# The first head's output product moved to between the first two pieces of the projection, in TensorE's step

## The edit

`project_out(b, g, 0)`, which adds the first head of unit n - 2 into the output product, is issued after piece 0 of the projection rather than after piece 3. It keeps its waits. `project_out(b, g, 1)` stays at the end of the step, and no other engine's program changes.

```diff
                 proj(b, g, x, 0)
+                project_out(b, g, 0)
                 proj(b, g, x, 1)
                 weigh_values(b, g, 0)
                 proj(b, g, x, 2)
                 weigh_values(b, g, 1)
                 proj(b, g, x, 3)
-                project_out(b, g, 0)
                 project_out(b, g, 1)
```

## The program it belongs to

```python
xn = layernorm(x)
qkv = xn @ Wqkv_w.T + Wqkv_b                    # q 16x128, k 8x128, v 4x256
p = softmax(q1 @ k1) - lam * softmax(q2 @ k2)   # causal, 8 heads
o = p @ v                                       # 256 wide per head
o = o * rsqrt(mean(o * o) + EPS) * subln_w * (1.0 - LAMBDA_INIT)
s = o.reshape(B, S, 2048) @ out_w.T + out_b     # the output product
f = sum over the top 2 experts of routes * (silu(xn @ gate) * (xn @ up)) @ down + bias
x + s * silu(f)
```

## Where the time went without the edit

| what | before |
|---|---|
| time, median of 3 (lowest to highest) | 767.67 us (766.36 to 771.31) |
| the profiled execution: its time, its span | 763.09 us, 761.3 us |
| TensorE busy, share of the span | 638.1 us, 84% |
| VectorE busy | 506.5 us, 67% |
| ScalarE busy | 457.7 us, 60% |
| GpSimd busy | 192.6 us, 25% |
| mean granted TensorE clock | 0.949 |

### One profiled run, no edit

The page is one execution under the profiler, slowest core; times in us unless marked ns, Lnnn a source line. Parts: engine busy times, 40 slices in busy tenths (PEclk is TensorE's granted clock), DMA queues, the critical chain, the costliest instruction groups (busy, mean ns, idle before and its releaser), DMA issues.

```text
span 761.3 us, 17689 instructions
## 1 busy us (share of the span) xinstructions
PE 638.1 (84%) x5397; PEld 498.8 (66%) x5398; DVE 506.5 (67%) x1186; ACT 457.7 (60%) x1347; POOL 192.6 (25%) x170
## 2 busy tenths in 40 slices
PE   0758878979889999989999998468999999999940
PEld 0546757868778888879898887343566666666630
DVE  4478966978869888869889899436544444444425
ACT  2578777558769889878989898426332323232302
POOL 1011112117883111112121211140232323222330
PEclk9988989899999999999999999778999999999995
DMA  9615465646796573753845754965987868787647
GB/s 312 214 22 118 122 123 110 118 105 143 165 224 132 99 174 73 145 131 78 168 105 92 182 105 112 262 157 113 169 142 116 168 111 164 114 157 121 112 63 227
DMA packets 245488, 105.89 MB, mean 139 GB/s; under 512 B 222529, under 2 KB 236097, under 8 KB 245409
## 3 DMA queue, kind: packets, MB, share of 16 engines
q1 hardware_dynamic: 234704, 83.87, 52.8%
q0 software_dynamic: 7488, 10.27, 7.7%
q10 hardware_dynamic: 3216, 10.77, 4.0%
HBM read 33.62 MB, written 16.69 MB: 66 GB/s over the span
## 4 chain that ended last, share of the span: by engine, by line
PE 40%; issue 18%; DMA 12%; DVE 11%; ACT 9%; POOL 7%; SPq 3%; ACTq 0%; DVEq 0%; POOLq 0%
PE PS L739 13%; PE PS L740 13%; PE PS L741 13%; DMA WK<-WK 7%; POOL xrow_dram L643 3%; POOL rm L690 2%; POOL WK L669 2%; DVE WK L1300 2%; SPq L425 2%; DMA y_dram<-WK 1%; DVE mx L1429 1%; ACT WK L1076 1%; DVE WK L1447 1%; ACT WK L1090 1%; DMA XTB<-GU 1%
## 5 line engine op out<-in xcount | busy, mean ns | idle before, releaser
L739 PE MATMUL PS<-WK 128*128 128x128 f16 (+1 forms) x448 | 119.4, 266 | 40.4 <-DMA WK<-WK 22.9
L739 PE MATMUL PS<-W,WK 128*128 128x256 f16 (+1 forms) x451 | 124.2, 275 | 15.6 <-DMA WK<-WK 15.6
L739 PE MATMUL PS<-XTB,W 128*128 128x256 f16 x384 | 106.6, 278 | 23.8 <-DMA XTB<-GU 20.9
L740 PE MATMUL PS<-W,WK 128*128 128x256 f16 (+1 forms) x451 | 124.0, 275 | 0.0
L741 PE MATMUL PS<-W,WK 128*128 128x256 f16 (+1 forms) x451 | 123.9, 275 | 0.0
L740 PE MATMUL PS<-WK 128*128 128x128 f16 (+1 forms) x448 | 119.6, 267 | 0.0
L741 PE MATMUL PS<-WK 128*128 128x128 f16 (+1 forms) x448 | 119.5, 267 | 0.0
L1023 ACT ACTIVATE WK<-PS,qkb 128x256 f16<-128x256 f32 x192 | 81.1, 486 | 50.9 <-PE PS L741 50.2
L740 PE MATMUL PS<-XTB,W 128*128 128x256 f16 x384 | 106.4, 277 | 0.0
L741 PE MATMUL PS<-XTB,W 128*128 128x256 f16 x384 | 106.2, 277 | 0.0
L729 POOL DMA_INDIRECT y_dram<-WK x39 | 61.0, 1563 | 174.1 <-DVE WK L1622 85.2
(11 more groups left out here) (188 smaller groups left out, 1488.8 us busy)
## 6 DMA issues: line engine op xcount, KB each, us to landing
stage<-in_wgu SPq DMA_DIRECT2D x16, 704.0 KB, 5.1
WK<-WK SPq DMA_TRANSPOSE x206, 3.1
GU<-in_wqkv ACTq DMA_DIRECT2D x3, 1024.0 KB, 12.4
stage<-in_wd ACTq DMA_DIRECT2D x4, 768.0 KB, 4.8
W<-in_wd ACTq DMA_DIRECT2D x4, 768.0 KB, 7.2
y_dram<-fb_s SPq DMA_DIRECT2D x17, 128.0 KB, 4.3
s_dram<-WK SPq DMA_DIRECT2D x8, 256.0 KB, 3.3
WK<-s_dram SPq DMA_DIRECT2D x4, 512.0 KB, 5.0
```

The lines of the kernel that those rows point to most:

```text
L739: nc.tensor.matmul(o, ah, bh, start=first, stop=False, **kw)
L740: nc.tensor.matmul(o, al_, bh, start=False, stop=False, **kw)
```

## Measured

Run time went up by 24.2%.

| what | before | after |
|---|---|---|
| time, median of 4 | 767.72 us (766.36 to 771.31) | 954.07 us (952.63 to 954.93) |
| ratio | | 1.2425 (95% interval 1.2385 to 1.2466) |
| the profiled execution: its time, its span | 763.09 us, 761.3 us | 952.63 us, 950.9 us |
| TensorE busy | 638.1 us | 691.2 us |
| VectorE, ScalarE, GpSimd busy | 506.5, 457.7, 192.6 us | 507.8, 455.5, 191.7 us |

What follows compares the result with a forecast made beforehand. The prediction took TensorE to bound the attention steps. It added 4.6 us in each of 29 steps, 133 us, less about 12 us for the early ones, to 767.7 us: 889 us, range 850 to 930.

Steps and rivals of the forecast that it cites:

- the direction: Whole kernel: the change makes it slower by over 1%, chance 0.95.
- the loop: Attention step, second piece's eviction through next transposes, landing, product and second piece: 17.3 us against 12.7 now.
- the size: Whole kernel: 121 us added to 767.7, for 889 us.
- TensorE is the limit: Attention steps: TensorE's matmuls run back to back, and a step takes about 12.7 us.
- the operand is late: First head's product at its new place: its transpose lands at 388.7, so TensorE stands for 2.9 us.
- The granted clock: New gaps in TensorE's work: a lower clock could add to the forecast; no time given.
- the ten early steps: Early steps among n = 2 to 30: already waiting in other places, they may absorb some of the 4.6 us.
- Every step taken as the ordinary step: Steps n = 2 to 30: each of 29 takes 4.6 us more, with a 3.0 us landing, 133 us.
- 12 us taken off for the early steps: Ten early steps: about 12 us off the 133 us, for delay absorbed in waits already there.
- The drain taken as free: Behind the steps n = 2 to 30: no time added, and the expert stage stays as it is.

## Review

### Why the direction and the loop were right and the size was wrong

The main cause of the 186 us is shown. The first head's product reads a tile that a DMA transpose brings, and at its new place, between the first and the second of the four pieces of the projection, it comes before that transpose has landed. TensorE, in order, stands still for 3.7 us and more in each step (82.1 us in 20 waits between 264 and 658 us). With everything at its new place but an operand that is there at once, a slice of the output weights, the kernel took 799.5 us instead of 954.1: the wait, with the lower clock that it brings, is worth 155 us. Of the other 32 us, 16 came from a wait that the same product meets in every fourth step, for VectorE to read the sum of the sequence before: with it taken away as well the kernel took 783.3 us. The last 17 are the place itself. The three parts were measured one after the other, each with the later ones absent; in the changed kernel the two waits overlap.

- **TensorE is the limit, and the operand is late: right.** The forecast read a stall of 2.9 us from the old schedule (second piece at 385.78, landing at 388.7). It came out at 3.81 us in a step of ordinary landing, because the first piece now ends earlier against the transposes. That did not matter in itself: the step is set by the loop, not by the stall.

- **The delay closes into a loop through ScalarE's eviction of the second piece: right.** The forecast put it together as eviction to the next group of transposes, third transpose, landing, product, second piece: 17.3 us. From the eviction at 529.47 to the next group at 538.03 are 8.56 us, as they were before (387.30 to 395.87, 8.57), and from a group to the product 6.02 us (519.17 to 525.19) against 5.9 reckoned. Two steps of the changed kernel kept their clock at 1.00, and they took 17.4 and 17.3 us (300.44 to 317.85, 635.03 to 652.30). With the gap filled by 26 idle matmuls, and the clock at 1.00, ordinary steps took 17.4 us. The Trainium skill, page "TensorE: Matmul & The Clock Gate", section "Architectural detail: the array is 16× 32×32, not 1× 128×128", says that TensorE may pull weight loads ahead of running matmuls while ScalarE and VectorE are strictly in order. The trace agrees that no more than that is to be had: no matmul of the second piece ran in the 3.81 us ahead of the waiting product, though its operands were there.

- **The granted clock: left out of the sum, and this is the step that failed.** The forecast named a lower clock in the new gaps but gave it no time. In 17 of the 19 steps between 278 and 652 us the clock went from 1.00 to 0.50 in the gap or soon behind it, in some for about 3 us (behind a wait of 3.81 us), in others for over 6 us (400 to 406.5, behind one of 4.48 us). What runs then is above all the product and the second piece, which the whole loop waits for: in the step from 519.17 us they took 4.28 us (525.19 to 529.47) where 2.8 were reckoned. Two measures of its price agree. With 36 idle matmuls in the gap, and the clock back at 0.98, the kernel took 924.9 us, 29 us less. And in the changed kernel itself the 15 steps from 317.85 to 635.03 us, without the one over the back edge of the hardware loop (415.67 to 440.82), took 19.5 us on average, 2.1 us more than the two at full clock: an estimate of 32 us for these 15 steps, of which late landings explain at most 1.4. So the clock is the largest part of the 65 us by which the forecast missed. The Trainium skill, page "TensorE: Matmul & The Clock Gate", section "HAM oscillation — how this bites in real kernels", tells of a matmul kernel that waits for a DMA in each turn of its loop and starts each turn's matmuls at the lower clock. The rows here agree for most steps, not for all: two of the 19 kept 1.00, one of them behind a wait of 3.90 us.

- **Where the miss lies.** By the two profiled executions it is 68 us: 40 in the 16 steps n = 12 to 27, which cost 7.1 us each instead of 4.6; 10 in the ten early steps; 7 in the last three that project and the one behind them; and 11 in the drain.

- **Every step taken as the ordinary step: wrong, and small here.** The forecast used a landing time of 3.0 us for all 29 steps. Of the 19 third transposes between 278 and 640 us, 16 landed in 3.0 to 3.1 us, two in 3.7 and one in 4.9, about 3 us more in all. It weighs more where the gap was filled by 26 matmuls: landings of 4.9 and 4.5 us made steps of 19.3 and 18.8 us there, against 17.4 with 3.0. While TensorE was the limit a late landing hid behind other matmuls; in the loop each one counts in full. What delays those landings was not tried. The step over the back edge of the hardware loop, 17.6 us before, became 25.2, 7.5 us more instead of 4.6.

- **12 us taken off for the early steps: too little taken off, from too small a price.** They were thought to wait elsewhere and to absorb a part. They cost 4.4 us each where later steps cost 7.1, so they did absorb, some 27 us by that measure. But 43.6 us were added there in all, against the 34 forecast (10 steps at 4.6 less 12), because the price of a step had been put too low.

- **The drain taken as free: wrong.** From the last but one row store to the end another 10.9 us were added, 9.5 of them in the steps that no longer project and 1.4 in the expert stage, which the forecast had rightly left as it is.

- **Not seen: the place costs something by itself.** The 17 us that stay when both waits are gone are measured; why is read from the trace and was not tried by itself. There seems to be a second loop in the step: low half of the last piece, second scores, first piece, product, second piece, its eviction. In the run with the operand at hand TensorE waited for that low half 14 times between 260 and 470 us, 14.4 us in all. Moving 1.3 us of product into this loop makes the step 13.4 us, longer than the 12.4 us of the step that has the product at its old place. In the changed kernel the loop through the transpose is longer and hides it.

A run with the product one place later, behind the second piece, took 869.9 us. With ScalarE's eviction out of the loop, its squares, which read a product that stands behind the late one, waited instead. Such a step took 14.6 us where the clock stayed at 1.00 and 16.3 where it fell to 0.50: 14.0 to 14.6 had been forecast for it at full clock, so there too the loop was about as long as reckoned, and the clock made the difference.

### What to carry to other kernels

In a kernel whose busiest engine runs without gaps, moving a consumer ahead of its operand's landing costs more than the stall: follow what the stalled engine owes to the engine that makes the next operand, add up that loop, and compare its length with the step. Then price what runs directly behind the gap at TensorE's lower clock, since that is the very work the loop waits for. And do the sum with the slow landings, not with the median one: a landing time that was hidden before counts in full once it is in the loop.

### What the runs showed of the hardware that was not expected

- Adding work made a kernel faster: 36 more matmuls in each of 29 steps took it from 954.1 to 924.9 us, with the granted clock at 0.98 from 260 to 470 us where it had been 0.87 in the attention steps.
- The clock did not answer to the length of a single gap alone. In the changed kernel it stayed at 1.00 through a wait of 3.90 us and fell behind one of 3.81. It fell to 0.50 behind a wait of 2.18 us in the run with the product one place later, where it had stayed at 1.00 through one of 2.21 a step before.
- The same small transpose, of the first head's outputs, took 3.0 to 3.1 us to land in most steps. In the run with 26 idle matmuls it took 4.9 us in one step, though SyncE's queue had issued nothing but the step's transposes by then.
